# A scan kernel: delta repeated over partitions by DMA from memory, du alone split and spread by matmul

### What is the reference?

```python
u     = silu(conv(in_proj_w @ ctx) + conv_b)              # (b, 256 channels, 256 positions)
dt_lo, Bm, Cm = split(x_proj_w @ u, (8, 16, 16))
delta = softplus(dt_proj_w @ dt_lo + dt_proj_b)
A     = -exp(A_log)
state[t] = state[t-1] * exp(delta[t] * A) + (delta[t] * u[t]) * Bm[t]     # 256 channels x 16 states
y     = sum over the 16 states of state[t] * Cm[t] + D * u
x     = x + tanh(g_xattn) * (y * silu(layernorm(x)))
logits = layernorm(x) @ gate_w + gate_b;  top 2 of 8 experts
x     = x + tanh(g_ffn) * mean of the 2 chosen relu(layernorm(x) @ expert_w + expert_b)
```

### What was edited?

- delta is no longer split. It is written once to memory as fp32 rows (`delta_rows`), and for each step from the third on one DMA reads 8 rows of 4 KB, each repeated over 16 partitions (512 KB in all), straight into `da`; ScalarE takes the exp in place. `da` becomes five buffers of a whole step, and a load is issued four steps ahead, once the scan has left its buffer.
- The split, the trip through memory and the spread matmul carry du alone, with half the columns.
- The PSUM bank that delta gave up goes to du: four banks, and TensorE may run 3 banks ahead instead of 2. ScalarE runs 4 banks ahead instead of 2.
- The stores and gathers of the parts are placed as tasks of the schedule of their own on the same queue as the loads.

```diff
-PE_AHEAD = 2
-ACT_AHEAD = 2
-DA_RING = 4
-DU_RING = 3
+PE_AHEAD = 3
+ACT_AHEAD = 4
+DA_STEPS = 5
+LOAD_AHEAD = 4
+DU_RING = 4
 RING = 7
...
 PREPARE = (("dt_lo", -26), ("b_rep", -25), ("c_rep", -24), ("dt0", -22), ("dt1", -22), ("soft", -20), ("delta", -19),
-           ("high", -18), ("rest", -17), ("mid", -12), ("low", -9))
-PREPARE_1 = (("c_rep", 0), ("dt0", 0), ("dt1", 0), ("soft", 0), ("delta", 3), ("high", 4), ("rest", 5), ("mid", 7),
-             ("low", 8))
+           ("high", -18), ("out", -16), ("rest", -17), ("turn0", -16), ("gather0", -14), ("mid", -12), ("low", -10),
+           ("turn1", -10), ("gather1", -8), ("turn2", -7), ("gather2", -5))
+PREPARE_1 = (("c_rep", 0), ("dt0", 0), ("dt1", 0), ("soft", 0), ("delta", 3), ("high", 4), ("out", 4), ("rest", 5),
+             ("turn0", 5), ("gather0", 6), ("mid", 7), ("turn1", 8), ("low", 8), ("gather1", 9), ("turn2", 10),
+             ("gather2", 11))
...
-        turn = nc.dram_tensor("turn", (NB, PARTS, 2, H, P, L), BF16).ap()
+        turn = nc.dram_tensor("turn", (NB, PARTS, H, P, L), BF16).ap()
+        delta_rows = nc.dram_tensor("delta_rows", (NB, H, STRIP, NJ, L), F32).ap()
...
-        vals_rest = sb("vals_rest", [P, 2, H, L])
-        parts = sb("parts", [P, 2, PARTS, 2, H, L], BF16)
-        stack = sb("stack", [PARTS * STRIP, 2, 2, H * NJ, L], BF16)
-        da = sb("da", [P, DA_RING, BANK])
+        vals_rest = sb("vals_rest", [P, H, L])
+        parts = sb("parts", [P, 2, PARTS, H, L], BF16)
+        stack = sb("stack", [PARTS * STRIP, 2, H * NJ, L], BF16)
+        da = sb("da", [P, DA_STEPS, NJ * L])
...
-        delta_ps = pb("delta_ps", [P, 2, BANK])
+        delta_ps = pb("delta_ps", [P, 1, BANK])
         du_ps = pb("du_ps", [P, DU_RING, BANK])
...
+        def da_of(m):
+            return da[:, m // NU % DA_STEPS, m % NU * BANK:(m % NU + 1) * BANK]
+        def spreads_before(step):
+            return len([i for i in range(DIRECT, step + 1) if i % DA_STEPS == step % DA_STEPS])
...
-            def turn_parts(b):
-                if b >= 2:
-                    sp.wait_ge(delta_ready, NU * SB * (b - 1))
+            def send(b, n, hs):
+                sp.wait_ge(vals_done, parcels(b, n))
+                for h in range(hs.start, hs.stop):
+                    sp.dma_start(delta_rows[b, h].rearrange("q j l -> j q l"), vals[:, 0, h]).then_inc(
+                        sent_out[parcels(b, n) - 1], 16)
+            def spread_delta(step):
+                b, s = divmod(step, SB)
+                h, k = divmod(s, NK)
+                sp.wait_ge(sent_out[h if b == 0 else parcels(b) - 1], 16 if b == 0 else 16 * H)
+                if step >= DA_STEPS:
+                    sp.wait_ge(scanned, NU * (step - DA_STEPS + 1))
+                rows = delta_rows[b, h, k * GC:(k + 1) * GC].rearrange("c (n j) l -> c n (j l)", n=1)
+                sp.dma_start(da[:, step % DA_STEPS, :], rows.broadcast_to([GC, NS, NJ * L])).then_inc(
+                    spread_in[step % DA_STEPS], 16)
+            def turn_part(b, n, hs, part):
+                sp.wait_ge((high_done, mid_done, low_done)[part], parcels(b, n))
+                sp.dma_start(turn[b, part, hs].rearrange("h p l -> p h l"),
+                             parts[:, b % 2, part, hs]).then_inc(turned_out[part], 16)
+            def gather_part(b, n, hs, part):
+                if b >= 2 and part == 0:
                     sp.wait_ge(du_ready, NU * SB * (b - 1))
-                for n, hs in enumerate(halves_of(b)):
-                    for part, done in enumerate((high_done, mid_done, low_done)):
-                        sp.wait_ge(done, parcels(b, n))
-                        sp.dma_start(turn[b, part, :, hs].rearrange("v h p l -> p v h l"),
-                                     parts[:, b % 2, part, :, hs]).then_inc(turned_out[part], 16)
-                        if part:
-                            gather_part(b, n, hs, part - 1)
-                    gather_part(b, n, hs, PARTS - 1)
-            def gather_part(b, n, hs, part):
                 sp.wait_ge(turned_out[part], 16 * parcels(b, n))
-                for which in range(2):
-                    source = turn[b, part, which, hs].rearrange("h (j c) l -> c (h j) l", c=STRIP)
-                    groups = slice(hs.start * NJ, hs.stop * NJ)
-                    sp.dma_start(stack[part * STRIP:(part + 1) * STRIP, b % 2, which, groups],
-                                 source).then_inc(turned_in[parcels(b, n) - 1], 16)
+                source = turn[b, part, hs].rearrange("h (j c) l -> c (h j) l", c=STRIP)
+                groups = slice(hs.start * NJ, hs.stop * NJ)
+                sp.dma_start(stack[part * STRIP:(part + 1) * STRIP, b % 2, groups],
+                             source).then_inc(turned_in[parcels(b, n) - 1], 16)
...
-            turn_parts(0)
+            for n, hs in enumerate(halves_of(0)):
+                send(0, n, hs)
+                turn_part(0, n, hs, 0)
+                for step in range(max(DIRECT, n * NK), min((n + 1) * NK, DA_STEPS)):
+                    spread_delta(step)
+                for part in range(1, PARTS):
+                    gather_part(0, n, hs, part - 1)
+                    turn_part(0, n, hs, part)
+                gather_part(0, n, hs, PARTS - 1)
             sp.dma_start(ew[:], ew_in).then_inc(ld_ew, 16)
...
+            every = slice(0, H)
+            for bank, tasks in enumerate(SCHEDULE):
+                step = bank // NU + LOAD_AHEAD
+                if bank % NU == 0 and DA_STEPS <= step < STEPS:
+                    spread_delta(step)
                 for task in tasks:
-                    if task[0] == "low":
-                        turn_parts(task[1])
+                    if task[0] == "out":
+                        send(task[1], 0, every)
+                    for part in range(PARTS):
+                        if task[0] == f"turn{part}":
+                            turn_part(task[1], 0, every, part)
+                        if task[0] == f"gather{part}":
+                            gather_part(task[1], 0, every, part)
...
-                nc.gpsimd.tensor_tensor(vals_rest[:, :, hs], vals[:, :, hs], parts[:, b % 2, 0, :, hs],
+                nc.gpsimd.tensor_tensor(vals_rest[:, hs], vals[:, 1, hs], parts[:, b % 2, 0, hs],
                                         ALU.subtract).then_inc(rest_done, 1)
...
-                act.wait_ge(delta_ready, m + 1)
-                if m >= DA_RING:
-                    act.wait_ge(scanned, m - DA_RING + 1)
+                step = m // NU
+                if step < DIRECT:
+                    act.wait_ge(delta_ready, m + 1)
+                elif m % NU == 0:
+                    act.wait_ge(spread_in[step % DA_STEPS], 16 * spreads_before(step))
                 for j in range(JB):
                     at = m % (NU * SB) * JB + j
                     cols = slice(j * L, (j + 1) * L)
-                    ins = nc.scalar.activation(da[:, m % DA_RING, cols], delta_ps[:, m % 2, cols], ACT.Exp,
-                                               scale=a_neg[:, at:at + 1])
+                    ins = nc.scalar.activation(da_of(m)[:, cols], delta_ps[:, 0, cols] if step < DIRECT else da_of(m)[:, cols],
+                                               ACT.Exp, scale=a_neg[:, at:at + 1])
...
+                        for sent in sent_out[0 if b == 1 else parcels(b - 2):parcels(b - 1)]:
+                            dve.wait_ge(sent, 16 if b == 1 else 16 * H)
...
-                    return nc.tensor.matmul(bank, spread[:, k, :], stack[:, b % 2, which, strips, :], start=True,
+                    return nc.tensor.matmul(bank, spread[:, k, :], stack[:, b % 2, strips, :], start=True,
...
-                if m >= 2:
-                    pe.wait_ge(da_ready, m - 1)
-                spread_into(m, delta_ps[:, m % 2, :], 0).then_inc(delta_ready, 1)
+                if m >= NU * DIRECT:
+                    return
+                if m >= 1:
+                    pe.wait_ge(da_ready, m)
+                spread_into(m, delta_ps[:, 0, :], 0).then_inc(delta_ready, 1)
```

More of the change, by code:

```diff
@@ L246, in flamingo_block @@
         turned_out = [sem(f"turned_out{part}") for part in range(PARTS)]
+        sent_out = [sem(f"sent_out{n}") for n in range(H + NB - 1)]
+        spread_in = [sem(f"spread_in{n}") for n in range(DA_STEPS)]
         turned_in = [sem(f"turned_in{n}") for n in range(H + NB - 1)]
@@ L271, in in_bank @@
         def in_bank(q, h):
-            return (delta_ps[:, 0, :], delta_ps[:, 1, :], du_ps[:, 0, :], du_ps[:, 1, :])[q * H + h]
+            return (delta_ps[:, 0, :], du_ps[:, 0, :], du_ps[:, 1, :], du_ps[:, 2, :])[q * H + h]
         def v(name, i=None):
@@ L382, in _ @@
                 sp.dma_start(eb_rows[part:part + 1, :], ebp[:, part, :]).then_inc(eb_moved, 16)
-            for tasks in SCHEDULE:
-                for task in tasks:
-                    if task[0] == "low":
-                        turn_parts(task[1])
+            every = slice(0, H)
```

(22 more changed lines are left out.)

### Where does the old version spend its time?

How to read it: one execution, slowest core, us unless ns; L and a number is a source line. 1 busy time by engine, 2 the same in 40 slices (tenths; PEclk the granted TensorE clock), 3 DMA queues, 4 the chain that set the end, 5 groups by cost and what they waited for, 6 DMA issues and landing times.

```text
span 244.2 us, 2798 instructions
## 1 busy us (share of the span) xinstructions
PE 189.2 (78%) x880; PEld 104.3 (43%) x880; DVE 178.9 (73%) x279; ACT 131.7 (54%) x290; POOL 127.8 (52%) x110
## 2 busy tenths in 40 slices
PE   3775993398449777993976799999679973969994
PEld 1232861034001334551443346556325651648882
DVE  0697669979999794899997849987876587224244
ACT  2559584398344567773572853675493550242452
POOL 0303654197709478760993999799299340024000
PEclk9976899559555579999799657999955997786999
DMA  7600349303410302200004005000000000000000
GB/s 227 230 0 0 105 131 306 109 0 86 129 43 0 85 3 60 69 4 1 0 15 136 0 3 150 0 0 24 0 1 0 24 1 21 0 0 0 24 21 21
DMA packets 17214, 12.42 MB, mean 51 GB/s; under 512 B 1736, under 2 KB 16560, under 8 KB 17072
## 3 DMA queue, kind: packets, MB, share of 16 engines
q1 hardware_dynamic: 15872, 11.14, 15.3%
q10 hardware_dynamic: 1328, 1.10, 1.4%
HBM read 8.03 MB, written 4.19 MB: 50 GB/s over the span
## 4 chain that ended last, share of the span: by engine, by line
PE 45%; DVE 21%; issue 13%; POOL 10%; ACT 9%; DMA 1%; SPq 0%; DVEq 0%; POOLq 0%; ACTq 0%
PE work L984 16%; DVE state L756 7%; PE work L883 6%; PE y_ps L943 4%; DVE du_ps L747 4%; PE du_ps L899 3%; POOL state L495 3%; PE delta_ps L899 3%; PE work L982 3%; PE work L970 2%; PE delta_ps L875 2%; PE du_ps L902 2%; DVE sp_fix L725 1%; ACT da L537 1%; DVE conv L705 1%
## 5 line engine op out<-in xcount | busy, mean ns | idle before, releaser
L495 POOL TENSOR_TENSOR state<-state,c_rep 128x1024 f32<-128x1024 f32 x31 | 74.8, 2416 | 53.7 <-DVE state L756 53.6
L756 DVE TENSOR_TENSOR_SCAN state<-da,du_ps 128x512 f32<-128x512 f32 x64 | 77.3, 1209 | 0.0
L984 PE MATMUL work<-ew,xnt 128*128 128x256 f32 x256 | 72.9, 417 | 0.0
L537 ACT ACTIVATE da<-delta_ps,a_neg 128x256 f32<-128x256 f32 x128 | 53.4, 470 | 33.3 <-PE delta_ps L899 30.9
L638 ACT ACTIVATE relus<-work,mask 128x256 f32<-128x256 f32 x64 | 30.1, 473 | 50.2 <-PE work L984 44.2
L747 DVE TENSOR_TENSOR du_ps<-du_ps,b_rep 128x512 f32<-128x512 f32 x64 | 43.9, 685 | 15.1 <-PE du_ps L899 10.4
L984 PEld LDWEIGHTS work<-ew,xnt 128*128 128x128 f32 x256 | 49.0, 213 | 10.2 <-issue 1.4
L899 PE MATMUL du_ps<-stack,spread 96*128 96x512 bf16 x60 | 28.0, 467 | 26.5 <-DVE state L756 23.5
L943 PE MATMUL y_ps<-state,gather 128*32 128x256 f32 x256 | 25.6, 480 | 5.0 <-DVE state L863 3.7
L899 PE MATMUL delta_ps<-stack,spread 96*128 96x512 bf16 x60 | 28.3, 471 | 0.0
L899 PEld LDWEIGHTS du_ps<-stack,spread 96*128 96x128 bf16 x60 | 6.8, 113 | 43.1 <-DVE state L756 34.0
(11 more groups left out here) (92 smaller groups left out, 216.0 us busy)
## 6 DMA issues: line engine op xcount, KB each, us to landing
turn<-parts SPq DMA_DIRECT2D x9, 256.0 KB, 2.6
stack<-turn SPq DMA_DIRECT2D x18, 128.0 KB, 2.9
ew<-ew_in SPq DMA_DIRECT2D x1, 2048.0 KB, 8.6
xs<-x_in ACTq DMA_DIRECT2D x1, 1024.0 KB, 7.9
out<-x SPq DMA_DIRECT2D x8, 128.0 KB, 1.7
turn<-parts SPq DMA_DIRECT2D x6, 128.0 KB, 2.0
stack<-turn SPq DMA_DIRECT2D x12, 64.0 KB, 2.1
ctx<-ctxt SPq DMA_DIRECT2D x2, 256.0 KB, 4.6
```

The costliest lines, as they stand in the source:

```text
L495: nc.gpsimd.tensor_tensor(strips, strips, c_wide, ALU.mult).then_inc(scaled, 1)
L537: ins = nc.scalar.activation(da[:, m % DA_RING, cols], delta_ps[:, m % 2, cols], ACT.Exp, scale=a_neg[:, at:at + 1])
L756: nc.vector.tensor_tensor_scan(state[:, m // NU % RING, cols], da[:, m % DA_RING, :], du_ps[:, m % DU_RING, :], 0.0, ALU.mult, ALU.add).th ...
L984: ins = nc.tensor.matmul(ps, xnt[:, b, t, k, :], ew[:, k, cols], start=False, stop=(k == 1))
```

### What were the times without the change?

| | before |
|---|---|
| median of three runs | 245.85 us (243.36 to 246.72) |
| the profiled execution | 246.11 us, span 244.2 us, mean granted clock of TensorE 0.811 |
| TensorE (PE) busy | 189.2 us, 78% |
| VectorE (DVE) busy | 178.9 us, 73% |
| ScalarE (ACT) busy | 131.7 us, 54% |
| GpSimd (POOL) busy | 127.8 us, 52% |

### Did it help?

The kernel became slower: 268.01 us median (265.63 to 269.56) beside 246.28 us before (median of four runs, one more than in the section ahead), a ratio of 1.09 with a 95% interval of 1.0799 to 1.1002. The profiled execution took 265.63 us, with a span of 263.8 us against 244.2.

What follows compares the result with a forecast made beforehand. VectorE was taken to set the pace while the scans run, about 30 to 202 us, its products and scans alone 121 us. Sum: 246 - 7 (du wait) - 2 (split) + 2 (opening traffic) = 239 us, range 231 to 247.

Steps and rivals of the forecast that it cites:

- the opening costs 2 us: Opening: a 2 us delta store and two loads, some 2 us each, precede du's later parts on one queue; 2 us lost.
- A step's 3.5 us to landing: Delta loads: 512 KB lands in about 3.5 us, estimated between 2.0 us for 128 KB and 8.6 us for 2 MB.
- in the steady part the loads hide, with four steps of lead: Steady part: a step takes about 5 us and loads are issued four steps ahead, so they should hide.
- 7 for du's wait: VectorE waiting for du from TensorE, 10.4 us between 36 and 200 us: 7 us of it counted as gained.
- 2 for GpSimd's split: Split on GpSimd, 8.9 + 8.7 us, is halved; some VectorE operations stretch beside it; 2 of those 9 us gained.
- the way to a slower kernel: Opening and one in-order queue: 6 us, loads behind 2 MB 2 us, little du gain: about 253 us; slower over 2% 0.17.

### Why was the prediction wrong?

The prediction was 239 us (231 to 247); the kernel took 268.

- **Main cause.** A load of one step's delta, 8 rows each repeated over 16 partitions, runs on about half of the DMA engines: with such loads in flight the DMA share was 0.54 and the rate 129 GB/s. With the same bytes asked for as 16 repeats of 8 rows, and nothing else changed but the numbering of the partitions, the share was 1.01, the rate 218 GB/s, and the kernel took 248.2 us instead of 268.0: 20 of the 22 us. In the profiled runs 10.4 us of that came back by the ninth of 32 steps and 8.3 us behind it. Counted packet by packet, 8 packets of 4 KB of the slow loads were in flight at a time, and 16 or more of the quick ones, each packet about as long (287 and 299 ns). The Trainium skill states the rule on its page DMA: Bandwidth & Descriptors (section Rules for kernel authors, the row on using all 16 engines): an outermost dimension smaller than 16 confines the whole transfer to at most that many engines. The trace agrees, with 0.54 at eight rows and 1.01 at sixteen.
- **The step that failed: the opening costs 2 us.** I counted the two first loads, ahead of du's later parts in one queue, at some 2 us of traffic each, between the landing of 128 KB and of 2 MB in the kernel before. Those transfers have the 128 partitions outermost; I took size alone and not shape. At 129 GB/s a load takes 4.1 us of traffic, the store of du's mid part behind two of them took 10.4 us, and by the ninth step the scan was 19.6 us behind. The shape is not all that this term lacked: with sixteen outermost the scan was still 9.2 us behind at the ninth step (82.5 us against 73.3), and with the 2 MB of weights moved back as well 3.7 us (77.0). So 2 us was too little for loads at full speed too; what makes up the last 3.7 us was not isolated. A step's 3.5 us to landing failed in the same way: the change in its better shape still showed 4.8 us.
- **The second step that failed: in the steady part the loads hide, with four steps of lead.** From the ninth step on they nearly hid with quick loads (ScalarE waited 5.5 us for them in all), and did not with these. The lead is one of issue; the queue has to keep up. ScalarE waited 15.0 us for loads between 92 and 130 us, and that held VectorE up by a way that the prediction does not have. ScalarE works in order: an exponential stood 5.1 us for its load until 110.4 us, and the normalized rows (`xn`) that TensorE needs for the gate came behind it. VectorE waited 9.6 us for the gate's logits, until 122.9 us; at the same place with sixteen outermost it waited 2.9. So the fourteenth step was another 6 us behind, and from the ninth step to the end the changed kernel took 170.9 us, as before. Its waits for du had fallen there, to 3.0 us, but the waits for logits took the gain back (VectorE of the changed kernel, 92.9 us to the end; the logits were 11.9 us before and 11.2 with sixteen outermost):

```profile
DVE logits L831 <- PE work L1019: 18.0, 4, 9.6
DVE du_ps L794 <- PE du_ps L946: 3.0, 3, 1.4
```

- **Right in size: the gain of 9 us, 7 for du's wait and 2 for GpSimd's split.** With sixteen outermost the part from the ninth step on takes 162.6 us instead of 170.9, 8.3 us less, and a kernel that loads a quarter of the bytes gives the same 162.6. Of the du wait I counted 7 us: from the ninth step on, VectorE's waits for du went from 8.7 us before to 1.5 with sixteen outermost, 7.2 less (kernel before, then sixteen outermost):

```profile
DVE du_ps L747 <- PE du_ps L899: 8.7, 7, 2.3
```

```profile
DVE du_ps L794 <- PE du_ps L946: 1.5, 2, 1.0
```

  With the expert weights later as well, the list of VectorE's waits from the ninth step on holds no wait for du; it begins with

```profile
DVE logits L831 <- PE work L1019: 13.5, 4, 6.5
```

  The 2 us for GpSimd did not come the way I counted them: the split did halve there (17.6 us to 9.8), but VectorE's operations did not get shorter, 122.0 us busy from the ninth step on before and 122.9 with sixteen outermost. That the sum comes out at 8.3 is in this part luck. Which edit removed du's wait was not isolated either: the fourth bank, the longer lead and the delta matmuls were changed together in every run.
- **Right place, wrong weight: the way to a slower kernel.** It named the opening, the one queue and the 2 MB ahead of a load, 8 us together, and gave 253 us. The place was right, the price was again that of full-speed loads: with sixteen outermost the opening cost 9.2 us. The one queue is not enough: with the loads in another queue the kernel still took 263.8 us, though ScalarE then had to wait for the scans before it could issue them, so that the queue's own price stays open. Moving the 2 MB back gave 6.5 us with quick loads (248.2 to 241.7) and nothing with slow ones (269.7).
- **Not the main cause:** ScalarE's lead of four banks is in every run, also in the one that took 241.7 us. TensorE's granted clock fell from 0.811 to 0.765 on average. But with sixteen outermost it was at its lower level, 1.2 GHz (0.50), all the way from 60 to 100 us, after TensorE had been busy for 9.7 of the 24 us before, and that kernel is 20 us quicker. What the clock costs by itself was not isolated.

### What carries over to other kernels?

Price a transfer by its shape and not by its bytes: take the rate from a row whose outermost dimension is the same, and where a broadcast makes it small, see whether the repeat can stand outermost instead, by renumbering partitions in the constants. A lead in steps hides latency and not a lack of rate: add up all that shares the DMA engines in the tightest stretch, and expect small transfers on the critical path to pay for large ones in flight, as they did here from another queue too. And ask what else stands in order behind an engine that waits for a load: here it was the gate. A DMA share that sits at half while transfers are queued was here the sign that shape, not bandwidth, was the limit.

### What did the runs show of the hardware?

- With loads of the same 512 KB from the same 4 KB rows in flight, the rate was 129 GB/s with eight rows outermost and 218 GB/s with sixteen repeats outermost; per full share of the DMA engines the two rates are alike (239 and 216 GB/s). Eight packets of 4 KB were in flight at a time with eight rows outermost, 16 or more with sixteen repeats.
- A packet of 4 KB of such a repeated row took 246 ns with eight rows outermost and 235 ns with sixteen repeats (medians, 25 to 200 us); in the kernel before, the packets of a plain 512 KB load (`direct`, 128 rows of 4 KB) took 172 ns. Whether the repeat or the other traffic makes the difference was not tried.
- A second queue does not shield a small transfer: 64 KB took 1.7 us with no load in flight and 6.8 us with loads in another queue.
- The 2 MB of weights took 8.6 us before, 9.1 in the changed kernel, 10.8 with sixteen outermost (9.6 when asked for later there) and 12.6 when asked for among the slow loads: a large transfer, too, took longer beside others.
